# Separate accumulator columns for odd and even tiles in a quantised feed-forward kernel, and an earlier copy on VectorE

## The edit

Tiles with an odd number put the sums of their down-projection into columns 256 to 511 (as 32-bit columns) of the bank `yt_ps`, whose lower half takes the turned y; even tiles keep `o_ps`. One semaphore that counted the results read becomes two, for even and odd tiles. The even down-projection waits for the even result before it, the odd one for the odd result before it and for the copy of the turned y. The turning of y waits for the odd result before. The turned g of tile 30 goes to `o_ps`, no longer to `yt_ps`. In even steps VectorE copies the turned y before it takes the maximum of g.

```diff
--- before.py
+++ after.py
@@ -155,7 +155,7 @@
         y_max_done, y_step_done = sem("y_max_done"), sem("y_step_done")
         g_max_done, g_rec_done, o_scale_done = sem("g_max_done"), sem("g_rec_done"), sem("o_scale_done")
         o_ready = sem("o_ready")
-        result_ready = sem("result_ready")
+        result_read = [sem("result_even"), sem("result_odd")]
         last_up, last_g, last_max_done = sem("last_up"), sem("last_g"), sem("last_max_done")
         last_rounded, last_turned, last_g_t = sem("last_rounded"), sem("last_turned"), sem("last_g_t")
         last_guarded, sum_scaled, sum_added = sem("last_guarded"), sem("sum_scaled"), sem("sum_added")
@@ -169,6 +169,7 @@
 
             return row.rearrange("p (c n two) -> p c n two", c=HK // 2, two=2)[:, c, :, part]
 
+        odd_sums = yt_ps[:, 2 * D:4 * D].bitcast(F32)
         last_sums = [y_ps, h_ps[0][:, 0:HALF], h_ps[0][:, HALF:H], h_ps[1][:, 0:HALF]]
 
         block = ctx.enter_context(nc.Block())
@@ -194,7 +195,7 @@
                     sp.dma_start(diag[:, :, C * j:C * j + C], rows).then_inc(mix_in[parity], 16)
 
             def store(pair):
-                sp.wait_ge(result_ready, 2 * pair + 2)
+                sp.wait_ge(result_read[1], pair + 2)
                 sp.dma_start(out_rows[:, bass.ds(2 * pair, 2), :],
                              x_tiles[:, bass.ds(2 * pair, 2), :]).then_inc(stored, 16)
 
@@ -237,7 +238,7 @@
             with sp.Fori(2 * (QUADS - 4), TILES // 2 - 2) as pair:
                 store(pair)
             for tile in (TILES - 2, TILES - 1):
-                sp.wait_ge(result_ready, tile - 1)
+                sp.wait_ge(result_read[tile % 2], TILES // 2)
                 sp.dma_start(out_rows[:, tile:tile + 1, :], x_tiles[:, tile:tile + 1, :]).then_inc(stored, 16)
             sp.wait_ge(stored, 16 * (TILES // 2 + 1))
 
@@ -336,6 +337,8 @@
                 pe.wait_ge(y_mag_ready, pair + 1)
                 if not isinstance(pair, int) or pair >= 1:
                     pe.wait_ge(y_t_ready, pair)
+                if not isinstance(pair, int) or pair >= 4:
+                    pe.wait_ge(result_read[1], pair - 2)
                 for e in range(2):
                     for c in range(DK):
                         ins = nc.tensor.transpose(yt_ps[:, (e * DK + c) * P:(e * DK + c + 1) * P],
@@ -389,7 +392,8 @@
 
                 pe.wait_ge(g_int_ready, s + 1)
                 if isinstance(s, int) and s == TILES - 2:
-                    turned = yt_ps
+                    turned = o_ps[:, :].bitcast(F16)
+                    pe.wait_ge(result_read[0], s // 2)
                 else:
                     turned = gt_ps
                     if not isinstance(s, int) or s >= 1:
@@ -408,14 +412,17 @@
                     ins = nc.tensor.transpose(turned[:, n * P:(n + 1) * P], pairs[:, c * P:(c + 1) * P], ident[:, :])
                 ins.then_inc(last_turned, 1)
 
-            def down(s, k):
+            def down(s, k, i=None):
 
                 pe.wait_ge(g_t_ready, s + 1)
-                sums = o_ps
+                sums = odd_sums if k % 2 else o_ps
                 if isinstance(s, int) and s >= TILES - len(last_sums):
                     sums = last_sums[s - TILES]
-                elif not isinstance(s, int) or s >= 1:
-                    pe.wait_ge(result_ready, s)
+                else:
+                    pe.wait_ge(result_read[k % 2], 2 * i + k // 2 - 1)
+                    if k % 2:
+                        pe.wait_ge(y_t_ready, min(2 * i + k // 2 + 2, 2 * QUADS) if isinstance(i, int)
+                                   else 2 * i + k // 2 + 2)
                 for c in range(HK):
                     ins = nc.tensor.matmul(sums[:, 0:D], every_other(g_t[:, k, :], c // 2, c % 2), w2_t[:, c, :],
                                            start=(c == 0), stop=(c == HK - 1))
@@ -437,7 +444,7 @@
             def step(i, k, stage1_n=None, parity=0):
                 s = QUAD * i + k
                 up(s, k, 2 * i + k // 2)
-                down(s - 4, k)
+                down(s - 4, k, i)
                 if stage1_n is not None:
                     stage1(i + 1, parity, stage1_n)
                 turn(s - 2, (k - 2) % RING)
@@ -597,10 +604,10 @@
 
                 dve.wait_ge(o_ready, s + 1)
                 dve.wait_ge(o_scale_done, s + 1)
-                sums = last_sums[s - TILES] if isinstance(s, int) and s >= TILES - len(last_sums) else o_ps
+                sums = last_sums[s - TILES] if isinstance(s, int) and s >= TILES - len(last_sums) else (odd_sums if k % 2 else o_ps)
                 row = x_all[:, bass.ds(s * D, D)]
                 nc.vector.scalar_tensor_tensor(row, sums[:, 0:D], o_scale_of(s, k), row,
-                                               ALU.mult, ALU.add).then_inc(result_ready, 1)
+                                               ALU.mult, ALU.add).then_inc(result_read[k % 2], 1)
 
             def weight_scale(total, mean, scale, ready):
 
@@ -654,8 +661,8 @@
                 s = QUAD * i + k
                 if not isinstance(s, int) or s >= 4:
                     result(s - 4, k)
+                copy_pair(pair - 1, 1 - n)
                 tile_max(s, k)
-                copy_pair(pair - 1, 1 - n)
                 pair_max(pair, n)
                 tile_rec(s, k)
                 pair_step(pair, n)
@@ -668,6 +675,8 @@
                 nc.vector.memset(place[:, :], value).then_inc(const_set, 1)
             nc.vector.memset(zeros[:, :], 0.0).then_inc(zeros_ready, 1)
             nc.vector.memset(mean_of[:, :], 1.0 / (H * D)).then_inc(zeros_ready, 1)
+            for read in result_read:
+                nc.vector.engine_nop().then_inc(read, 1)
             dve.wait_ge(cond_in, 16)
             clamp_conditions(cond_f[:, :], cond_i[:, :], cond_wrap[:, :], cond_f[:, :]).then_inc(cond_ready, 1)
             dve.wait_ge(rows_ps, 1)
@@ -788,7 +797,7 @@
             def copy_turned(s, k):
 
                 act.wait_ge(gt_ps_ready, s + 1)
-                turned = yt_ps if isinstance(s, int) and s == TILES - 2 else gt_ps
+                turned = o_ps[:, :].bitcast(F16) if isinstance(s, int) and s == TILES - 2 else gt_ps
                 nc.scalar.activation(g_t[:, k, :], turned[:, 0:H // 2].bitcast(I8), ACT.Copy).then_inc(g_t_ready, 1)
 
             def step(i, k, stage1_n=None):
```

## What the kernel has to compute

```python
# x (128, 32, 256), conditions (128,), cond_w (200, 32, 32), w1 (1024, 256), w2 (256, 1024)
w = cond_w[conditions]
y = einsum('bct,bcd->bdt', x, w)              # mix the 32 channels of each sample
def act_quant(v):                             # per row of 256 (or 1024)
    scale = 127.0 / clip(max(abs(v), axis=-1), 1e-5)
    return clip(round(v * scale), -128, 127) / scale
def weight_quant(w):                          # ternary, one scale per matrix
    scale = 1.0 / clip(mean(abs(w)), 1e-5)
    return clip(round(w * scale), -1, 1) / scale
h = gelu(act_quant(y) @ weight_quant(w1).T)   # rows of 1024
out = x + act_quant(h) @ weight_quant(w2).T   # rows of 256
```

## Where the time went without the edit

| | before |
|---|---|
| median of 3 runs | 110.5 us (110.5 to 111.04) |
| profiled execution: time | 110.68 us |
| profiled execution: span on the core | 108.5 us |
| TensorE (PE) matmul busy | 93.7 us, 86% |
| VectorE (DVE) busy | 87.4 us, 81% |
| ScalarE (ACT) busy | 84.5 us, 78% |
| GpSimd (POOL) busy | 67.2 us, 62% |
| granted TensorE clock | 1.00 throughout |

### Its profile

The page is one execution under the profiler, slowest core; times in us unless marked ns, Lnnn a source line. Parts: engine busy times, 40 slices in busy tenths (PEclk is TensorE's granted clock), DMA queues, the critical chain, the costliest instruction groups (busy, mean ns, idle before and its releaser), DMA issues.

```text
span 108.5 us, 2531 instructions
## 1 busy us (share of the span) xinstructions
PE 93.7 (86%) x685; PEld 65.1 (60%) x685; DVE 87.4 (81%) x216; ACT 84.5 (78%) x111; POOL 67.2 (62%) x122
## 2 busy tenths in 40 slices
PE   0789775795999999999999999998999896999880
PEld 0278352373767585858585858585857584667760
DVE  4267558999698979897989798979897989799950
ACT  5025794397898998889888988898889888899940
POOL 6577762984837484748474847484748474858870
PEclk9999999999999999999999999999999999999999
DMA  1897566576204430453044304430202020202025
GB/s 24 303 281 214 181 201 198 197 210 193 37 0 123 170 108 13 124 172 109 15 135 155 109 12 148 142 109 12 97 0 97 0 97 0 97 3 97 6 97 193
DMA packets 14427, 12.15 MB, mean 112 GB/s; under 512 B 4308, under 2 KB 13652, under 8 KB 14420
## 3 DMA queue, kind: packets, MB, share of 16 engines
q1 hardware_dynamic: 13748, 11.15, 33.2%
q0 software_dynamic: 400, 0.66, 2.1%
q10 hardware_dynamic: 272, 0.26, 0.7%
HBM read 7.34 MB, written 4.72 MB: 111 GB/s over the span
## 4 chain that ended last, share of the span: by engine, by line
PE 32%; DVE 24%; ACT 17%; issue 13%; DMA 5%; POOL 4%; SPq 1%; ACTq 0%; DVEq 0%; POOLq 0%
PE o_ps L420 9%; PE h_ps L382 9%; ACT g L785 8%; DVE y_max L561 6%; ACT g_t L792 6%; DMA w_in<-in_w 5%; DVE g_max L585 5%; PE y_ps L359 4%; DVE y_t L580 4%; ACT y_mag L776 2%; POOL g_int L302 2%; PE gt_ps L399 2%; DVE x_all L602 2%; ACT w_abs L810 2%; PE h_ps L482 2%
## 5 line engine op out<-in xcount | busy, mean ns | idle before, releaser
L585 DVE TENSOR_REDUCE g_max<-g 128x1 f32<-128x1024 f32 x31 | 37.6, 1212 | 3.6 <-ACT g L785 3.4
L302 POOL TENSOR_SCALAR g_int<-g,g_inv 128x1024 int8<-128x1024 f32 x31 | 34.6, 1117 | 2.8
L785 ACT ACTIVATE g<-h_ps,h_scale 128x1024 f32<-128x1024 f32 x31 | 34.6, 1116 | 2.1 <-PE h_ps L382 2.1
L792 ACT ACTIVATE g_t<-gt_ps 128x1024 bf16<-128x1024 int8 x30 | 30.7, 1023 | 3.9 <-PE gt_ps L399 3.9
L382 PE MATMUL h_ps<-w_t,y_t 128*128 128x512 bf16 x124 | 31.9, 379 | 0.8 <-DVE y_t L642 0.5
L420 PE MATMUL o_ps<-w_t,g_t 128*128 128x256 bf16 x224 | 29.1, 273 | 1.7 <-DVE x_all L602 1.6
L420 PEld LDWEIGHTS o_ps<-w_t,g_t 128*128 128x128 bf16 x224 | 21.1, 98 | 12.7 <-issue 4.2
L298 POOL TENSOR_SCALAR g_inv<-g_rec 128x1 f32<-128x1 f32 x31 | 6.9, 223 | 24.3 <-DVE g_rec L594 23.9
L602 DVE SCALAR_TENSOR_TENSOR x_all<-o_ps,o_scale,x_all 128x256 f32 (+1 forms) x28 | 13.5, 483 | 4.7 <-PE o_ps L420 1.9
L776 ACT ACTIVATE y_mag<-y_ps,y_inv 128x256 f32<-128x256 f32 x30 | 12.6, 470 | 5.7 <-DVE y_inv L571 5.7
L359 PE MATMUL y_ps<-x_all,mix 128*128 (+1 forms) x60 | 16.3, 394 | 0.0
(11 more groups left out here) (103 smaller groups left out, 77.3 us busy)
## 6 DMA issues: line engine op xcount, KB each, us to landing
x_all<-in_x SPq DMA_DIRECT2D x7, 512.0 KB
out<-x_all SPq DMA_DIRECT2D x14, 256.0 KB, 2.2
w_in<-in_w SPq DMA_DIRECT2D x2, 512.0 KB, 4.6
w_in<-in_w SPq DMA_DIRECT2D x4, 256.0 KB, 3.1
x_all<-in_x SPq DMA_DIRECT2D x2, 256.0 KB, 5.4
mix_dram<-mix_samples SPq DMA_DIRECT2D x1, 512.0 KB, 3.0
mix<-mix_dram SPq DMA_DIRECT2D x24, 16.0 KB, 1.7
out<-x_all SPq DMA_DIRECT2D x2, 128.0 KB, 2.0
```

The lines of the kernel that those rows point to most:

```text
L302: nc.gpsimd.tensor_scalar(g_int[:, k, :], g[:, k, :], g_inv[:, k:k + 1], 1.0, ALU.mult, ALU.mult).then_inc(g_int_ready, 1)
L585: nc.vector.tensor_reduce(g_max[:, k:k + 1], g[:, k, :], AX.X, ALU.max, apply_absolute_value=True).then_inc(g_max_done, 1)
L785: nc.scalar.activation(g[:, k, :], h_ps[k % 2][:, :], ACT.Gelu_apprx_tanh, scale=h_scale[:, k:k + 1]).then_inc(g_ready, 1)
L792: nc.scalar.activation(g_t[:, k, :], turned[:, 0:H // 2].bitcast(I8), ACT.Copy).then_inc(g_t_ready, 1)
```

## Expected

The prediction took TensorE, with its wait for the one accumulator bank, to bound the kernel: 3.4 us in the loop and 0.3 behind it give 110.5 - 3.7 = 106.8, called 107.0 us for added waits, 8 in 10 between 106.4 and 108.5.

## Timing with the edit

The kernel now needs 3.1% less time.

The changed kernel takes 106.94 us (median of 4 runs, 105.9 to 107.08), the kernel before 110.5 us (median of 4, 109.39 to 111.04). The ratio is 0.969, 95% interval 0.9587 to 0.9793: faster. The profiled execution took 106.89 us, with a span of 105.0 us instead of 108.5 us, and the granted TensorE clock is 1.00 in both.

A forecast was written before the change was run, and what follows sets the result against it.

The forecast's parts named there:

- Step 1: Steady part: TensorE bounds the kernel; even down-projections wait for VectorE's read of the odd sums, losing 0.34 us a pair.
- Step 2: Loop's ten pairs: TensorE should run without gaps at 5.07 us a pair, saving 10 x 0.34 = 3.4 us.
- Step 3: VectorE's even steps: the earlier copy (0.41 us) fills the idle 0.39 us before the maximum; y_mag some 0.3 us sooner.
- Step 4: Behind the loop, where TensorE is idle 1.28 us for y_mag: about 0.3 us more saved.
- Step 5: One pair followed through at a pitch of 5.07: VectorE needs about 4.8 us without waits.
- The way to the other side: Copy holds VectorE, two new waits tie TensorE to VectorE: 0.1 us a pair more, 111.6 us; slower: 0.05.

## Looking back

### Why the time came out as predicted, and the reasons did not

**The main cause.** The kernel got faster, from 110.5 to 106.94 us, because VectorE now copies the turned y ahead of the maximum of g, not because the sums of odd tiles have columns of their own. The loop's pitch was set by a closed path between two engines: VectorE's maximum of g, its copy of the turned y, maximum of y and inverse, then ScalarE's y_mag, copy of the turned g and gelu, which releases VectorE's next maximum of g. The copy stood inside this path with 0.33 us and now lies in the time in which VectorE waited for gelu anyway (0.39 us before most of the even tiles' maxima). The pitch of a pair fell from 5.412 to 5.122 us. With the copy moved alone it was 5.121 us (107.62 us in all), with the sums split alone 5.429 us (110.36 us, 0.9994 of the kernel before).

**The sum.** From the even maximum at 29.43 to that at 89.00 eleven pairs took 59.57 us before; from 29.49 to 85.84 they take 56.35 now: 3.22 us less. From there to the next maximum, the last in the loop, it was 2.98 us and is 2.64, since the twelfth copy has left it too: 0.34 us. Together 3.56, less the 0.06 us by which the first of them starts later: the 3.5 us that the span lost.

**Step 1 of the prediction, that TensorE bounds the kernel and loses 0.34 us a pair to the wait for the one accumulator bank: wrong.** This is the step that failed. The wait was there, 0.31 us of idle time before one even down-projection, but it was the effect of a pitch set elsewhere. The profile names it in front of every second even down-projection only, five times in the ten pairs and 1.56 us together, where the prediction counted 3.4. TensorE waited for the read of the odd sums because that read stands behind y_inv in VectorE's order, so VectorE's lateness reached TensorE there. With a quarter of the down-projections' matmuls taken out of the kernel before, an estimated 0.44 us of work per pair, the pitch stayed at 5.416 us and the same wait only grew, to 0.57 us. With the bank split alone the wait moved to the odd down-projection; as its new wait makes a closed path through TensorE, that run alone would not have proved the point. The Trainium skill's page Perfetto Trace Analysis, in its section Optimization Strategy, says that the same gap repeating on the engine that should be saturated can mean that buffers are short. Here the gap repeated and pointed at the one bank, and the runs show that it was not the reason.

**Step 2, that the loop's ten pairs would run at TensorE's 5.07 us each and save 3.4 us: right in size, for the wrong reason.** The same rows measured 3.28 us. TensorE's work alone would give 5.07 and the closed path gives 5.12; the two are so close that the wrong one forecast the right figure, which was luck. Over these ten pairs TensorE did run at its own pace, 5.08 us each, but it only ran ahead: behind the loop it stood 1.29 us idle for y_mag, so the slower path decided the end. That TensorE is busy for all of 35 to 85 us after the change is no proof either: with a quarter of the down-projections' matmuls taken out of the changed kernel too, it took 106.96 us at 5.121 us a pair.

**Step 3, that the earlier copy fills VectorE's idle 0.39 us and brings y_mag forward by 0.3: right.** It was named as a help to the main effect and was all of the effect on the loop's pitch that a run shows. What the prediction did not do is follow y_mag on to the next gelu and the next maximum; that closes the path, 5.37 us from the even maximum at 56.53 to that at 61.90 and 5.46 from there to the one at 67.36, a mean of 5.41, which is the measured pitch.

**Step 4, another 0.3 us behind the loop: counted at the wrong place.** From the last turning of y in the loop to the one behind it TensorE needs 4.78 us as before (4.77). The last copy did bring 0.34 us, but TensorE, at 5.07 a pair, had meanwhile run just as far ahead of VectorE: the loop's last even maximum stands 1.29 us behind TensorE's last turning of y before (89.00 and 87.71) and 1.63 after (85.84 and 84.21). Instead, the turning of y just ahead of the ten pairs started 0.21 us earlier (28.32, not 28.53) and so made up part of the sum. That is chance as far as the runs show: kernels with the same work up to there differ by more (the turning before it came at 23.34 us in the changed kernel, and at 24.39 in the one with fewer matmuls in its down-projections, none of which had run yet).

**Step 5, that VectorE needs about 4.8 us a pair: too little.** With 0.27 us of work added outside the closed path VectorE's maximum no longer waited for gelu, and a pair took 5.19 us, so 4.92 without it; over ten pairs it was 5.273, so 5.00.

**The way to the other side**, the two new waits on the shared bank, show no idle time while the copy comes early. With the copy behind the maximum they are real, 0.2 us before most odd down-projections, and the pitch was 0.017 us longer than before. There the new wait replaced the old one, so its own price was not measured.

What stays open is whether the split gives anything on top of the earlier copy. Both kernels need 60.67 us from the third turning of y in the steady part to the last, and the intervals of their ratios to the kernel before (0.9652 to 0.9794 for the copy alone, 0.9587 to 0.9793 for both) overlap.

### What to carry to other kernels

A wait on the busiest engine says where it is held up, not what sets the pace. Start at an instruction that repeats, follow what released it back until the same instruction of the round before comes up, and add up the starts: the path whose sum is the measured pitch is the one to shorten. In it, look for an instruction that neither needs what stands before it nor feeds what comes after it, and put it where the engine waits anyway. If one engine's work per round is close to that sum, take some of that work out before believing that it is the limit; a full engine can be full because it happens to keep step.

### What was not expected of the hardware

Two engines that wait for each other once per round can hold a kernel at 5.41 us a pair while VectorE and ScalarE are busy for only 89% of the time (44.58 and 44.43 of the 50 us from 35 to 85), and TensorE for 97% (48.59). After the change the three are at 46.75, 46.95 and 50.00.

The gain of a pair is 0.29 us and not the copy's 0.33. Part of the rest shows at two of the ten pairs of the changed kernel: from the maximum at 44.79 to that at 50.03, and from 65.32 to 70.55, are 5.24 and 5.23 us, and the other eight take 5.04 to 5.13. The two lie four pairs apart, as the passes of the kernel's loop do, and around both VectorE stood idle ahead of a result, 0.46 us at 49.30 and 0.45 us at 69.82. In the kernel before, an idle time of 0.46 us is there as well (at 50.55), but in front of it lay the slack before the maximum, and the pitch around it is 5.38 us (45.70 to 51.08), no longer than elsewhere. What exactly takes the time at the end of a pass was not tested.
